# Graph attention: adjacency columns of the first two chunks copied within SBUF while the counts are made

**Profiler page.** How to read it: one execution, slowest core, us unless ns; L and a number is a source line. 1 busy time by engine, 2 the same in 40 slices (tenths; PEclk the granted TensorE clock), 3 DMA queues, 4 the chain that set the end, 5 groups by cost and what they waited for, 6 DMA issues and landing times. The chain is left out here.

```text
span 1688.4 us, 26273 instructions
## 1 busy us (share of the span) xinstructions
PE 1358.4 (80%) x9391; PEld 958.6 (57%) x9391; DVE 863.2 (51%) x1594; ACT 746.0 (44%) x1133; POOL 163.5 (10%) x205
## 2 busy tenths in 40 slices
PE   2658885799997149889427599999999999987598
PEld 2438885799997126656326444454444445557265
DVE  8479983699983437776179322121121211226455
ACT  0539996678864045665237411111111200014476
POOL 1200000000002511001252400000000000002010
PEclk9968885899996569999659799999999999995799
DMA  7003446946400534240320474637461773501011
GB/s 194 14 1 119 137 134 147 150 89 130 84 2 1 175 105 149 80 142 24 76 70 0 112 149 97 126 60 158 99 144 25 151 145 74 93 2 35 7 37 40
DMA packets 131354, 150.94 MB, mean 89 GB/s; under 512 B 20004, under 2 KB 122704, under 8 KB 130510
## 3 DMA queue, kind: packets, MB, share of 16 engines
q1 hardware_dynamic: 122542, 139.14, 35.9%
q0 software_dynamic: 8736, 10.77, 2.3%
HBM read 115.94 MB, written 34.22 MB: 89 GB/s over the span
## 5 line engine op out<-in xcount | busy, mean ns | idle before, releaser
L1730 PE MATMUL pa<-a_chunk,parts 125*128 125x500 f16 (+1 forms) x2100 | 409.5, 355 | 11.0 <-issue 5.9
L1730 PEld LDWEIGHTS pa<-a_chunk,parts 125*128 125x128 f16 x2100 | 192.6, 98 | 221.2 <-issue 19.6
L1797 ACT ACTIVATE rows_all<-rows_all 128x500 f16<-128x500 f32 (+1 forms) x42 | 24.2, 575 | 395.2 <-DVE rows_all L1862 395.2
L1862 DVE TENSOR_TENSOR rows_all<-pa,dinv_all 128x500 f32<-128x500 f32 (+1 forms) x42 | 26.2, 623 | 336.8 <-PE pa L1730 336.8
L977 PE MATMUL acc<-h,e_hi 125*125 125x257 f16 x1250 | 145.6, 276 | 14.7 <-ACT e_hi L908 14.7
L977 PEld LDWEIGHTS acc<-h,e_hi 125*125 125x125 f16 x1250 | 140.7, 138 | 15.0 <-ACT e_hi L908 15.0
L707 ACT ACTIVATE ai<-count 125x500 f16<-125x500 f32 (+1 forms) x175 | 107.0, 760 | 26.2 <-PE count L748 25.5
L1317 PE MATMUL pye<-w2p,hmp 128*128 128x256 f16 (+1 forms) x768 | 95.2, 290 | 22.6 <-DVE hmp L1408 14.6
L900 ACT ACTIVATE et<-s_part,t_bias 125x500 f32<-125x500 f32 (+1 forms) x175 | 101.0, 653 | 16.0 <-DMA s_part<-s_dram 13.4
L1317 PEld LDWEIGHTS pye<-w2p,hmp 128*128 128x128 f16 (+1 forms) x768 | 81.1, 111 | 36.6 <-issue 22.2
L954 DVE SCALAR_TENSOR_TENSOR et<-et,a_chunk 125x2500 f32<-125x2500 f32 (+1 forms) x35 | 86.6, 2475 | 26.1 <-DMA a_chunk<-AT_dram 26.1
(11 more groups left out here) (426 smaller groups left out, 2232.3 us busy)
## 6 DMA issues: line engine op xcount, KB each, us to landing
a_chunk<-AT_dram SPq DMA_DIRECT2D x22, 2734.4 KB
AT_dram<-at SPq DMA_DIRECT2D x25, 683.6 KB
w<-in_L_ffn_w SPq DMA_DIRECT2D x16, 1024.0 KB, 8.7
a_chunk<-AT_dram SPq DMA_DIRECT2D x22, 317.4 KB
a_chunk<-AT_dram SPq DMA_DIRECT2D x2, 2050.8 KB
buf_dram<-zeros SPq DMA_DIRECT2D x4, 1024.0 KB, 15.0
xe<-buf_dram SPq DMA_DIRECT2D x8, 512.0 KB
ybuf_dram<-yo POOLq DMA_DIRECT2D x24, 128.0 KB, 2.0
```

Source lines behind the costliest of these rows:

```text
L1730: mm = t_.matmul(pa[ch.k][m][:, 0:ch.nb * B], parts[l % 2][:, q, j, m * P:(m + 1) * P], a_chunk[:, ch.k, j, 0:ch.nb * B], start=(q == 0 an ...
```

**Old kernel.**

| what | us |
|---|---|
| median of 3 runs | 1695.18 |
| their range | 1690.7 to 1697.58 |
| the profiled execution's own time | 1689.97 |
| its span in the trace | 1688.4 |
| TensorE busy in the span | 1358.4 |
| VectorE, ScalarE busy | 863.2, 746.0 |

**Computes.**

```python
def _L0_gnn_ref(x, edge, W, a):
    h = x @ W
    src, dst = (edge[0], edge[1])
    s = h @ a[:f_out]
    t = h @ a[f_out:]
    logit = s[src] + t[dst]
    e = jnp.exp(-jax.nn.leaky_relu(logit, ALPHA))
    rowsum = jax.ops.segment_sum(e, src, num_segments=n)
    msg = e[:, None] * h[dst]
    h_prime = jax.ops.segment_sum(msg, src, num_segments=n)
    h_prime = h_prime / rowsum[:, None]
    return jax.nn.relu(h_prime)
...
edge_index = jnp.stack([src, dst])
x = x + _L0_gnn_ref(_layernorm(x, axis=-1), edge_index, L0_gnn_W, L0_gnn_a)
```

**Patch.** While the counts are made, each finished row block also goes from the row buffer to the two chunk buffers: two more transfers within SBUF, with the 3 and 4 blocks of columns that the first two chunks need. A row buffer is free again when all four transfers have landed (64 counts of the semaphore, not 32). The two rows of source terms are loaded at the head of the count stage. The attention stage then loads only chunks three to seven. For that `a_chunk` and `s_part` are allocated ahead of both stages, and to make room the one-hot buffers of the edge stage lie in `a_chunk`, and two buffers of a branch that these inputs don't take lie in other buffers.

```diff
@@ -374,7 +374,9 @@
         srcf, dstf = keep["srcf"], keep["dstf"]
         quot, rest, wrest, tmp = (s.sb(n, [B, EP]) for n in ("quot", "rest", "wrest", "tmp"))
         quot_b, wrest_b = s.sb("quot_b", [B, EP], BF16), s.sb("wrest_b", [B, EP, 2], BF16)
-        oh_q, oh_w = s.sb("oh_q", [B, EP, NB], BF16), s.sb("oh_w", [B, EP, NB + 1], BF16)
+        room = io["a_chunk"][:].rearrange("p k b n -> p (k b n)").bitcast(BF16)
+        oh_q = room[:, 0:EP * NB].rearrange("p (e q) -> p e q", q=NB)
+        oh_w = room[:, EP * NB:EP * (2 * NB + 1)].rearrange("p (e w) -> p e w", w=NB + 1)
         blk = s.sb("blk", [B, W, NB])
         picked = s.sb("picked", [B, W, NB])
         hist = s.sb("hist", [B, NB])
@@ -577,7 +579,8 @@
         s_oh, s_mm, s_ai, s_tr, s_at, s_deg, s_degacc, s_fin = (
             s.sem("B_" + n) for n in ("oh", "mm", "ai", "tr", "at", "deg", "degacc", "fin"))
         s_store = [s.sem(f"B_store{i}") for i in range(2)]
-        s_dinv = s.sem("B_dinv")
+        s_dinv, s_sp = s.sem("B_dinv"), s.sem("B_sp")
+        a_chunk, s_part = io["a_chunk"], io["s_part"]
         lo_v = keep["lo"][:].rearrange("e (b w) r -> e b w r", w=WB)
         code_v = keep["code"][:].rearrange("e (b w) r -> e b w r", w=WB)
         at_rows = io["AT_dram"].rearrange("(b j) i -> b j i", j=B)
@@ -610,9 +613,9 @@
 
 
         src_row = s.sb("src_row", [B, N])
-        src_row_i = s.sb("src_row_i", [B, N], I32)
+        src_row_i = oh_code[0:B].rearrange("e k w p -> e (k w p)")[:, 0:2 * N].bitcast(I32)
         dst_rel = s.sb("dst_rel", [B, EP])
-        oh_src = s.sb("oh_src", [B, 2, N], BF16)
+        oh_src = oh_lo[0:B].rearrange("e k w p -> e (k w p)")[:, 0:2 * N].rearrange("e (k n) -> e k n", k=2)
         oh_dst = s.sb("oh_dst", [B, 2, B], BF16)
         g_iota, g_row, g_rel, g_oh, g_mm, g_done, g_at = (s.sem("G_" + n) for n in ("iota", "row", "rel", "oh", "mm", "done", "at"))
         cgroups = [(i, min(i + CB, NB)) for i in range(0, NB, CB)]
@@ -646,7 +649,7 @@
                 def rows(jb, k, first, half):
 
                     if not first:
-                        dve.wait_ge(s_store[k], 32 * half)
+                        dve.wait_ge(s_store[k], 64 * half)
                         dve.wait_ge(s_deg, jb - 1)
                     for i in dve_groups:
                         a, b = tgroups[i]
@@ -711,7 +714,7 @@
                 def rows(jb, k, first, half):
 
                     if not first:
-                        act.wait_ge(s_store[k], 32 * half)
+                        act.wait_ge(s_store[k], 64 * half)
                         act.wait_ge(s_deg, jb - 1)
                     for i in act_groups:
                         a, b = tgroups[i]
@@ -728,7 +731,7 @@
                         for i, (a, b) in enumerate(cgroups):
                             ins = a_.activation(at[:, 0, a * B:b * B], bank(i)[:, 0:(b - a) * B], ACT.Copy)
                         ins.then_inc(g_at, 1)
-                        act.wait_ge(s_store[0], 32 * (jb + 1))
+                        act.wait_ge(s_store[0], 64 * (jb + 1))
 
             @block.tensor
             def _(pe):
@@ -812,26 +815,40 @@
 
             @block.sync
             def _(sp):
+                def store(jb, k):
+                    split_dma(sp, at_rows[jb], at[:, k, :], s_store[k])
+                    for q in range(2):
+                        first, w = ATT_FIRST[q] * B, ATT_SIZE[q] * B
+                        sp.dma_start(a_chunk[:, q, bass.ds(jb, 1), 0:w], at[:, k:k + 1, first:first + w]).then_inc(s_store[k], 16)
+
+                for q in range(2):
+                    first, w = ATT_FIRST[q] * B, ATT_SIZE[q] * B
+                    sp.dma_start(s_part[:, q, 0:w], bc(io["s_dram"][first:first + w], B, 0)).then_inc(s_sp, 16)
                 how = sp.value_load(captured, min_val=0, max_val=M)
                 with sp.If(how == M):
                     with sp.Fori(0, 12) as h:
                         for k in range(2):
                             sp.wait_ge(s_at, ND * (2 * h + k + 1))
                             sp.wait_ge(s_ata, NA * (2 * h + k + 1))
-                            split_dma(sp, at_rows[2 * h + k], at[:, k, :], s_store[k])
+                            store(2 * h + k, k)
                     sp.wait_ge(s_at, ND * NB)
                     sp.wait_ge(s_ata, NA * NB)
-                    split_dma(sp, at_rows[NB - 1], at[:, 0, :], s_store[0])
-                    sp.wait_ge(s_store[0], 32 * 13)
-                    sp.wait_ge(s_store[1], 32 * 12)
+                    store(NB - 1, 0)
+                    sp.wait_ge(s_store[0], 64 * 13)
+                    sp.wait_ge(s_store[1], 64 * 12)
                 with sp.If(how != M):
                     with sp.Fori(0, NB) as jb:
                         sp.wait_ge(g_at, jb + 1)
-                        split_dma(sp, at_rows[jb], at[:, 0, :], s_store[0])
-                    sp.wait_ge(s_store[0], 32 * NB)
+                        store(jb, 0)
+                    sp.wait_ge(s_store[0], 64 * NB)
                 sp.wait_ge(s_fin, 4)
                 sp.dma_start(io["dinv_dram"].rearrange("(b n) -> b n", n=B), dinv_t[:]).then_inc(s_dinv, 16)
                 sp.wait_ge(s_dinv, 16)
+                sp.wait_ge(s_sp, 32)
+
+
+ATT_SIZE = [3, 4, 3, 4, 3, 4, 4]
+ATT_FIRST = [sum(ATT_SIZE[:n]) for n in range(NC)]
 
 
 def graph_attention(nc, io, c, X, outer):
@@ -842,10 +859,8 @@
     HW = D + 1
     with Space(nc, outer) as s:
         h1, t_bias = io["h1"], io["t_bias"]
-        s_part = s.sb("s_part", [B, 2, CN])
-        a_chunk = s.sb("a_chunk", [B, 2, NB, CN], F16)
+        s_part, a_chunk = io["s_part"], io["a_chunk"]
         s_sl, s_chunk = ([s.sem(f"C_{n}{i}") for i in range(2)] for n in ("sl", "chunk"))
-        s_first = [s.sem(f"C_first{i}") for i in range(NB // UN)]
         s_exp, s_e, s_mm, s_rs, s_o, s_res = (s.sem("C_" + n) for n in ("exp", "e", "mm", "rs", "o", "res"))
         at_v = io["AT_dram"].rearrange("(b j) i -> j b i", j=B)
 
@@ -859,8 +874,7 @@
             acc = [[s2.ps(f"acc{k}_{b}", [B, HW]) for b in range(CB)] for k in range(2)]
             s_hi, s_lo = s2.sem("C_hi"), s2.sem("C_lo")
 
-            SIZE = [3, 4, 3, 4, 3, 4, 4]
-            FIRST = [sum(SIZE[:n]) for n in range(NC)]
+            SIZE, FIRST = ATT_SIZE, ATT_FIRST
 
             def groups(engine, step):
 
@@ -869,19 +883,14 @@
                         step(c_, c_ % 2, g, (c_ * GC + g) % 2, SIZE[c_])
 
             def landed(c_):
-                return c_ // 2 + 1
+                return c_ // 2
 
             with nc.Block() as block:
                 @block.sync
                 def _(sp):
-                    sp.dma_start(s_part[:, 0], bc(io["s_dram"][0:CN], B, 0)).then_inc(s_sl[0], 16)
-                    for i, sem in enumerate(s_first):
-                        js = slice(UN * i, UN * (i + 1))
-                        split_dma(sp, a_chunk[:, 0, js, :], at_v[:, js, 0:CN], sem)
-                    for c_ in range(1, NC):
+                    for c_ in range(2, NC):
                         k, at, w = c_ % 2, FIRST[c_] * B, SIZE[c_] * B
-                        if c_ >= 2:
-                            sp.wait_ge(s_e, GC * (c_ - 1))
+                        sp.wait_ge(s_e, GC * (c_ - 1))
                         sp.dma_start(s_part[:, k, 0:w], bc(io["s_dram"][at:at + w], B, 0)).then_inc(s_sl[k], 16)
                         split_dma(sp, a_chunk[:, k, :, 0:w], at_v[:, :, at:at + w], s_chunk[k])
 
@@ -891,7 +900,7 @@
 
                     def exponentials(c_, k, g, nb):
                         n = c_ * GC + g
-                        if g == 0:
+                        if g == 0 and c_ >= 2:
                             act.wait_ge(s_sl[k], 16 * landed(c_))
                         if n >= 3:
                             act.wait_ge(s_lo, n - 2)
@@ -945,10 +954,8 @@
 
                     def step(c_, k, g, q, nb):
                         n = c_ * GC + g
-                        if c_ == 0:
-                            dve.wait_ge(s_first[g], 32)
-                        elif g == 0:
-                            dve.wait_ge(s_chunk[k], 32 * (landed(c_) - (1 - k)))
+                        if g == 0 and c_ >= 2:
+                            dve.wait_ge(s_chunk[k], 32 * landed(c_))
                         dve.wait_ge(s_exp, n + 1)
                         es = et[:, n % 3, :, 0:nb * B]
                         v.scalar_tensor_tensor(es, es, 1.0, a_chunk[:, k, UN * g:UN * (g + 1), 0:nb * B],
@@ -2351,6 +2358,7 @@
         io["stats"] = k.sb("stats", [B, NB, 6])
         with Space(nc) as graph:
             io["h1"], io["t_bias"] = graph.sb("h1", [B, 2, NB, D + 1], F16), graph.sb("t_bias", [B, NB])
+            io["a_chunk"], io["s_part"] = graph.sb("a_chunk", [B, 2, NB, CN], F16), graph.sb("s_part", [B, 2, CN])
             with Space(nc, graph) as edges:
                 keep = {"srcf": edges.sb("srcf", [B, EP]), "dstf": edges.sb("dstf", [B, EP]),
```

**Outcome.** New time over old: 0.990, so faster.

The changed kernel took 1678.34 us (median of 6 runs, 1673.79 to 1682.23) beside 1695.01 us of the kernel before (6 runs). The ratio is 0.990, with a 95% interval from 0.988 to 0.992. Timed again later, it took 1677.25 us beside 1690.33 us: ratio 0.9917, interval 0.990 to 0.9935, or 11 to 17 us less. The profiled execution took 1677.24 us, with a span of 1675.6.

A forecast was written before the change was run, and what follows sets the result against it. Attention was taken as bound by TensorE once it runs, and by transfers around its first two chunks. The terms 5.5 + 11.1 - 1 = 15.6 us off 1695.2 gave about 1679.5 us, 8 times in 10 between 1672 and 1690.

The forecast's parts named there:

- the idle time at the change from the first chunk to the second: Attention, second chunk: TensorE's 9.72 us idle and the slower 15 matmuls behind it both go, 9.7 + 1.4 = 11.1 us less.
- The start of the attention: Attention's head: exponentials start with the stage, first high part at about 284.6 instead of 290.16, 5.5 us less.
- the slow clock of the first matmuls: Start of the attention: the slow clock at TensorE's first group stays; no gain was claimed.
- The failed step: End of the count stage: only the last block's added transfers can show, by about 1 us more.
- the share of 0.49: Count stage: DMA share goes from 0.38 to about 0.49, scaled by bytes for 219 KB more per block beside 763 KB.
- The blocks of the count stage were not slowed: Count stage: the added copies should have room in every block, since a row buffer is refilled two blocks after its store.
- always be free in time: Count stage: a row buffer is refilled two blocks after its store, so the copies should have room.
- The feared case of 1.2 us per block: Count stage: badly spread 125-row transfers add 30 us over 25 blocks, 1709 us; chance of slower by over 0.5% 0.05.

**Why the prediction was right, and which step of it was not.**

**The time.** Forecast was 1679.5 us, 15.6 us less; measured were 1678.3 and, timed again, 1677.3 us, which is 16.7 and 13.1 us less (second interval 11 to 17). The number was met, but with one term far too small: the steps as the traces have them give 11.8 and 13.6 us, so the closeness to 15.6 is in part luck.

**Main cause: the idle time at the change from the first chunk to the second.** The attention goes over the counts in seven chunks of columns. Before, the second chunk's load stood in the queue behind the first chunk's five pieces, and VectorE waited 14.6 us for it. Behind that wait, in VectorE's order, stood also the low part of the first chunk's last group, so TensorE stood idle for 9.7 us with 15 matmuls of the first chunk left, and these took 3.25 us instead of 1.82, with a granted clock of 0.56 after the pause. The forecast, that both go when the chunk is in place, was 11.1 us. Measured from the first to the last matmul of the attention: 220.3 us before and 209.4 after, 10.9 us less, and 12.5 us less in a second pair of traces. With the second chunk's copy alone, and the first loaded as before, this stretch took 210.1 us and the kernel 1680.4 beside 1693.3 us; with all copies made but every load put back TensorE stood idle for 8.7 us again and the kernel took 1696.0 us. How much of the late landing was the place in the queue, how much the fourth block of columns that the first chunk's load brought without need (610 KB a piece), and how much the third chunk's load that started before the second had landed, stays open.

**The start of the attention: right in itself.** The forecast was that the exponentials need not wait for source terms nor the products for adjacency, 5.5 us. From the last store of the count stage to the first matmul it took 14.4 us before and 9.15 after: 5.2 us less. That the slow clock of the first matmuls would stay was right too: the first 30 took 5.28 us before and 5.77 after, where later groups of 30 take 3.48.

**The failed step: the end of the count stage.** The forecast gave the added transfers "about 1 us", at the end of the stage. The queue waits there until all row buffers have been copied out. Before, these transfers were through when the last sums were ready: the store of `dinv_t`, the stage's last work, was issued 0.3 us after the copy that fills `dinv_t` began. After, it was issued 4.6 us after, so the term is 4.3 us, more than four times its size, and the first matmul comes 1.1 us later than before. The forecast counted bytes only, spread evenly, and gave no working for its 1 us. (It set 219 KB beside 763 KB, in two units; in one unit it is 214 beside 763, and the share of 0.49 stays.) The DMA share over 138 us of counts rose from 0.39 to 0.55, where bytes give 0.49 to 0.50, and after the last block it stood at 0.32 and 0.31 for 2 us, which is what five of sixteen engines make (0.3125). When both copies went out as 112 and 13 partitions, that plateau was gone and the wait was 2.5 us: by one trace of each, 2.1 us of the tail were the uneven spread, and 2.2 us the added transfers, their bytes and their issue together. The Trainium skill, page "DMA: Bandwidth & Descriptors", section "Why a DMA increments its semaphore by 16 and not by 1", says that a copy runs on the largest number of engines up to 16 that divides the slowest dimension of both sides. By that rule 125 rows run on 5. The plateau of 0.31 to 0.32 agrees; which engines were busy no row shows.

**The blocks of the count stage were not slowed,** as forecast. Each block ends with a degree sum; from the first of the 25 to the last it took 140.7 and 141.6 us in two traces of the kernel before, and 141.8 and 142.0 after, so at most about 1 us in 25 blocks. That a row buffer (from which a finished row block is copied out) would always be free in time was not quite right: in the last two blocks VectorE waited 3.4 and 3.5 us for it. It cost no block time, as the last five sums were spaced over 22.16 us (253.85 to 276.01) before and 22.16 us (255.93 to 278.09) after. But it is part of the tail: the last row block was in its buffer 4.8 us before the last sum, and is so now only 3.7 us before it, so its transfers start 1.1 us later. The feared case of 1.2 us per block did not come, though its premise, a bad spread, was true: there was room for it in a block's time.

**The sum.** By the traces it is 5.2 + 10.9 - 4.3 = 11.8 us in the first pair and 5.3 + 12.5 - 4.2 = 13.6 in the second, against 15.6 forecast. The 16.7 us of the first timing are more than that. The spans of the first pair differ by 12.8 us; 3.0 us of it lie behind the attention, and they look like chance, since the mixture of experts, the next large stage, took 257.0 us in one trace of the kernel before and 252.6 in another, 252.8 after, and the counts were 2.1 us later in return. The timing that agrees best is the second, 13.1 us.

**Half of the change shows no gain of its own.** With only the first chunk copied and the second loaded from HBM as soon as the attention began, no product waited for a transfer, the stretch of matmuls took 209.5 us, and the kernel 1675.5 beside 1693.3 us (ratio 0.9914, the changed kernel in its two timings 0.990 and 0.9917). With the first chunk's load out of the queue the second chunk's came in time, by about 2 us, so no run shows what its copy adds.

**What to carry to other kernels.**

When a buffer's first load delays its second, take the first out of the queue, and the second may come in time by itself. Look also at what stands behind the wait in the waiting engine's order: here the work that TensorE lacked needed nothing from the late load. Transfers added to a producer's loop can be free in every turn and still show in full at its end, where the next stage waits for the last of them: size that tail by the busiest DMA engine, not by the mean share. A copy of 125 rows that is repeated in a loop is worth trying as 112 and 13: it shortened the tail here by 2.1 us, though the time of the kernel did not show it clearly.

**What the runs showed of the hardware.**

- Two copies of 125 rows per block, 214 KB together, raised the DMA share from 0.39 to 0.55 over 138 us of counts, and left a plateau of 0.31 to 0.33 behind the last block in three traces. After the 112 and 13 split there was none.
- Issuing took longer for the copies than for the row stores: two copies took 1.9 us in the loop, where the two parts of a row store took 0.85, and 2.25 against 1.63 us behind the loop. In the loop both have an address that depends on its counter; what makes the difference no run shows.
- The same kernel's mixture took 252.6 us in one execution and 257.0 in another, and its attention 222.0 and 220.3. A single pair of traces can hold 4.4 us of this in one stage and 1.7 in another, against some 16 that were to be explained here.
